# Feed-forward bias rows copied into PSUM by ScalarE instead of multiplied in by TensorE, with new step orders

**Trace summary.** One profiled execution on the slowest core, in us unless ns is written; L12 is line 12 of the kernel. 1 busy time (PEld: TensorE's weight loads), 2 busy tenths in 40 slices (PEclk: granted clock), 3 DMA queues, 4 the chain that ended last, 5 costly groups with the idle time before them and its releaser, 6 DMA issues.

```text
span 706.3 us, 10776 instructions
## 1 busy us (share of the span) xinstructions
PE 637.2 (90%) x3528; PEld 488.9 (69%) x3528; DVE 579.8 (82%) x1395; ACT 501.9 (71%) x1046; POOL 391.0 (55%) x364
## 2 busy tenths in 40 slices
PE   2899899999999999999998999999899999996840
PEld 2787777776778767767776787777677777764620
DVE  7647877986998689878978897998699899898792
ACT  3324348676778867896798679788977878598891
POOL 7325165748537644684376358467546715735533
PEclk9999999999999999999999999999999999998985
DMA  7834048325544734375256336454643544554362
GB/s 227 212 61 132 19 113 173 107 88 178 130 104 160 173 82 114 133 190 104 73 178 155 83 123 172 100 146 164 131 118 130 170 75 140 146 112 120 110 131 87
DMA packets 39694, 91.18 MB, mean 129 GB/s; under 512 B 10416, under 2 KB 11718, under 8 KB 39638
## 3 DMA queue, kind: packets, MB, share of 16 engines
q0 software_dynamic: 31392, 82.48, 44.3%
q1 hardware_dynamic: 8246, 8.02, 4.5%
HBM read 49.97 MB, written 20.99 MB: 100 GB/s over the span
## 4 chain that ended last, share of the span: by engine, by line
PE 35%; ACT 10%; DVE 4%; issue 2%; another core or an unknown queue 1%; POOL 0%; DVEq 0%; ACTq 0%; POOLq 0%
PE pP L921 27%; ACT squares L532 4%; ACT rows L551 2%; PE pT L973 2%; PE pF L1018 2%; PE pT L1007 2%; PE pF L1031 2%; ACT nT L560 1%; PE pF L1028 1%; ACT sd L524 1%; PE pS L980 1%; ACT rows L577 1%; DVE rows L856 1%; ACT L507 1%
## 5 line engine op out<-in xcount | busy, mean ns | idle before, releaser
L532 ACT ACTIVATE squares<-rows,nmean 125x512 bf16<-125x512 f32 x200 | 142.2, 715 | 22.1 <-DVE nmean L880 13.5
L391 POOL DMA_INDIRECT x_rows<-in_x_dram,node_idx x40 | 47.1, 1178 | 83.8 <-DVE rows L875 59.8
L395 POOL DMA_INDIRECT out_dram<-rows,node_idx x40 | 46.0, 1150 | 68.2 <-ACT rows L577 58.6
L856 DVE SCALAR_TENSOR_TENSOR rows<-pF,rows 125x512 f32<-125x512 f32 x80 | 52.1, 687 | 20.6 <-PE pF L1031 14.9
L395 POOL DMA_INDIRECT out_dram<-rows,edge_idx x40 | 44.1, 1104 | 44.5 <-ACT rows L577 31.9
L921 PE MATMUL pP<-xTd_hi,wq_hi 128*128 128x500 f32 x160 | 65.0, 406 | 2.7 <-DVE att L801 2.5
L921 PE MATMUL pP<-xTs_hi,wv_hi 128*128 128x500 f32 x160 | 66.7, 417 | 0.0
L921 PE MATMUL pP<-wo_hi,aT_hi 128*125 128x512 f32 x160 | 64.5, 403 | 1.2 <-DVE aT_lo L818 0.9
L391 POOL DMA_INDIRECT x_rows<-in_x_dram,edge_idx x40 | 46.3, 1157 | 30.9 <-DVE wo_lo L596 19.0
L921 PE MATMUL pP<-xTs_hi,wv_lo 128*128 128x500 f32 x160 | 63.0, 394 | 0.0
L921 PE MATMUL pP<-wo_lo,aT_hi 128*125 128x512 f32 x160 | 63.0, 394 | 0.0
(11 more groups left out here) (183 smaller groups left out, 1729.6 us busy)
## 6 DMA issues: line engine op xcount, KB each, us to landing
x_rows<-be_all POOLq DMA_DIRECT2D x40, 512.0 KB
dst_row<-in_dst_dram SPq DMA_DIRECT2D x9, 250.5 KB
q<-in_L_gnn_Wq_dram SPq DMA_DIRECT2D x1, 1024.0 KB, 5.6
rows<-in_L_gnn_Wk_dram SPq DMA_DIRECT2D x1, 1024.0 KB
rows<-in_L_gnn_Wv_dram SPq DMA_DIRECT2D x1, 1024.0 KB, 9.0
x_rows<-in_L_gnn_Wo_dram SPq DMA_DIRECT2D x8, 128.0 KB
xd<-in_x_dram,dst_idx POOLq DMA_INDIRECT x40
xs<-in_x_dram,src_idx POOLq DMA_INDIRECT x40
```

Source lines behind the costliest of these rows:

```text
L391: pool.indirect_dma_start(rows, None, x, bass.IndirectOffsetOnAxis(ap=table[:, column:column + 1].bitcast(U32), axis=0), bounds_check=N - ...
L395: pool.indirect_dma_start(out, bass.IndirectOffsetOnAxis(ap=table[:, column:column + 1].bitcast(U32), axis=0), rows, None, bounds_check=N ...
L532: ins = act.activation(squares[:, t, :], w[n][:, t, :], ACT.Square, bias=nmean[c][n][:, t:t + 1], accum_out=sq[c][n][:, t:t + 1])
L856: dve.scalar_tensor_tensor(w[n][:, t, :], pF[1 - t][0:R, :], 1.0, w[n][:, t, :], ALU.mult, ALU.add, accum_out=sums[2][n][:, t:t + 1]).then ...
```

**Old kernel.**

| what | before |
|---|---|
| time, median of 3 (lowest to highest) | 713.06 us (711.26 to 714.23) |
| profiled execution: its time, its span | 708.07 us, 706.3 us |
| TensorE products busy | 637.2 us (90% of the span) |
| TensorE weight loads busy | 488.9 us (69%) |
| VectorE busy | 579.8 us (82%) |
| ScalarE busy | 501.9 us (71%) |
| GpSimd busy | 391.0 us (55%) |
| granted TensorE clock, mean | 0.979 of full speed |

**Computes.**

```python
q = (h @ Wq).reshape(n, H, DK)
k = (h @ Wk).reshape(n, H, DK)
v = (h @ Wv).reshape(n, H, DK)
e = einsum('ehd,ehd->eh', k[src], q[dst]) / sqrt(DK)
ex = exp(e - segment_max(e, dst)[dst])
attn = ex / segment_sum(ex, dst)[dst]
o = segment_sum(attn[:, :, None] * v[src], dst).reshape(n, DM) @ Wo
x = _layernorm(h + o, ln1_g, ln1_b)
f = relu(x @ W1 + b1) @ W2 + b2
y = _layernorm(x + f, ln2_g, ln2_b)
out = _layernorm(h + y)
```

**Modification.** Per job, ScalarE now clears the hidden region of pF[0] and copies the bias rows (b2 + ln1_b, laid out on all partitions) into pF[1] in a step "seed", and copies them into pF[0] behind the ReLU. F1 and F2 add to what lies there; the two products with ones are gone. One step BITS at the start writes both banks once with TensorE, so that later products add. The bias rows come from a load of b2 and an accumulating DMA of ln1_b; the split into bf16 rows, its trip through DRAM and the tile of ln2_b are gone, and the addition of ln2_b to the rows (step "be") reads it from DRAM. All orders in PLAN are new; of the diff of PLAN, ScalarE's lines with the table functions are shown, with their middle-round keys as the third number.

```diff
-PERIOD = 7603
-SLOT_PERIOD = {"N0": 7603, "N1": 7596}
+PERIOD = 7684
+SLOT_PERIOD = {"N0": 7684, "N1": 7682}
...
-S 23436 65809 89612 89475 104368; LN 26844 66446 90261 89610 105566; XP 31203 66688 90540 89870 105727;
...
-<E0.z 101450 102182 102640 129861 259250; E1.sd 93982 98335 97581 121802 170134;
...
+S -1168 97413 136014 135812 147416; LN 26603 113388 136180 136311 151824; XP 29831 113404 136396 136433 155041;
...
+E1.sd 133115 144208 144278 169270 225406; E1.norm 142107 144622 144498 174546 228282;
...
         weighted scanned carried a_hi a_lo hx_done""".split()
         names += """st_done mv_done nm1 sq1 sd1 rs1 nb1_done n1_done turned nT_done h_filled h_done f_filled xr_done x2_done nm2 sq2 sd2 t_done rs2
-        y_done nm3 sq3 sd3 rs3 shifted rows_done last_rows_done""".split()
+        y_done nm3 sq3 sd3 rs3 shifted rows_done cleared seeded_0 seeded_1 last_rows_done""".split()
         names += [f"{what}_{slot}" for slot in SLOTS for what in ("x_loaded", "be_added", "out")]
...
                 sp.dma_start(g1_col[:, :], g1.rearrange("(k p) -> p k", p=P)).then_inc(s["w1_loaded"], 16)
                 sp.dma_start(be1_col[:, :], be1.rearrange("(k p) -> p k", p=P)).then_inc(s["w1_loaded"], 16)
-                sp.dma_start(bias_col[:, 0, :], b2.rearrange("(k p) -> p k", p=P)).then_inc(s["w1_loaded"], 16)
                 for h in range(2):
...
                 sp.dma_start(w2[DFF * h:DFF * h + DFF, :], W2).then_inc(s["w2_loaded"], 16)
             on.wait_ge("xs_loaded", 64)
-            for tile, vec in ((g1_all, g1), (be2_all, be2), (g2_all, g2)):
+            for tile, vec in ((g1_all, g1), (g2_all, g2)):
                 sp.dma_start(tile[:, :], to_all(vec, D)).then_inc(s["all_loaded"], 16)
+            sp.dma_start(bias_all[:, :], to_all(b2, D)).then_inc(s["b2_loaded"], 16)
             wo_rows = Wo.rearrange("(h m d) n -> h d m n", h=HEADS, m=KC)
             for h in range(HEADS):
                 sp.dma_start(stage["o"][HD * h:HD * h + HD, :, :], wo_rows[h]).then_inc(s["wo_loaded"], 16)
-            on.wait_ge("bias_zero", 1)
-            on.wait_ge("bias_steps", 6)
-            with nc.allow_non_contiguous_dma("short columns, once"):
-                sp.dma_start(bias_dram.rearrange("a (k p) -> p a k", p=P), bias_parts[:, :, :]).then_inc(s["bias_kept"], 16)
-            on.wait_ge("bias_kept", 16)
-            for h in range(2):
-                sp.dma_start(bias_b[DFF * h:DFF * h + 3, :], bias_dram).then_inc(s["bias_loaded"], 16)
             for i in range(1, ROUNDS):
...
                     for t in range(2):
                         gather(xr_wide[2 + n][:, t, :], edge_idx, 4 * i + 2 * n + t, f"x_loaded_E{n}")
+                elif step == "BIAS":
+                    on.wait_ge("b2_loaded", 16)
+                    pool.dma_start(bias_all[:, :], to_all(be1, D), accum_op=ALU.add).then_inc(s["bias_loaded"], 16)
                 elif step == "SAVE":
...
                     n = SLOTS.index(slot)
                     if what == "be":
-                        on.wait_ge("all_loaded", 48)
                         if slot[0] == "N":
                             on.wait_ge("n1_done", nth("act.norm", slot, i))
                         else:
                             on.wait_ge("hx_done", 4 * i + 2 * (n - 2) + 2)
-                        pool.dma_start(xr_wide[n], be2_all[:, :].rearrange("p (a d) -> p a d", a=1).broadcast_to([P, 2, D]),
+                        pool.dma_start(xr_wide[n], bass.AP(tensor=be2.tensor, offset=be2.offset, ap=[[0, P], [0, 2], [1, D]]),
                                        accum_op=ALU.add).then_inc(s[f"be_added_{slot}"], 16)
...
                         on.wait_ge("h_filled", nth("pe.F1", slot, i))
                         act.activation(hT[:, :], pF[0][:, 0:R], ACT.Relu, bias=b1_col[:, :]).then_inc(s["h_done"], 1)
+                        on.wait_ge("h_done", nth("act.F1", slot, i))
+                        act.activation(pF[0][0:R, :], bias_all[0:R, :], ACT.Copy).then_inc(s["seeded_1"], 1)
+                    elif what == "seed":
+                        on.wait_ge("bits_set", 1)
+                        on.wait_ge("bias_loaded", 16)
+                        before = job_before(i, slot)
+                        if before:
+                            on.wait_ge("x2_done", 2 * nth("dve.x2", before[1], before[0]))
+                        act.activation(pF[0][:, 0:R], ident[:, 0:R], ACT.Copy, scale=0.0).then_inc(s["cleared"], 1)
+                        act.activation(pF[1][0:R, :], bias_all[0:R, :], ACT.Copy).then_inc(s["seeded_0"], 1)
                     elif what == "sq":
...
                     dve.tensor_copy(fill_idx[0:R, :], pP[1][0:R, 0:CT]).then_inc(s["fill_kept"], 1)
                 elif step == "FW":
-                    on.wait_ge("w1_loaded", 96)
+                    on.wait_ge("w1_loaded", 80)
                     for k in range(KC):
                         dve.tensor_scalar(w1[:, k, :], w1_raw[:, k, :], g1_col[:, k:k + 1], None, ALU.mult).then_inc(s["w1_done"], 1)
                 elif step == "B1":
                     on.wait_ge("b1_folded", 1)
                     dve.tensor_tensor(b1_col[:, :], pF[0][:, 0:1], b1_col[:, :], ALU.add).then_inc(s["b1_done"], 1)
-                elif step == "BS":
-                    on.wait_ge("w1_loaded", 96)
-                    dve.tensor_tensor(bias_col[:, 0, :], bias_col[:, 0, :], be1_col[:, :], ALU.add).then_inc(s["bias_steps"], 1)
-                    for part in range(3):
-                        on.wait_ge("bias_steps", 2 * part + 1)
-                        dve.tensor_copy(bias_parts[:, part, :], bias_col[:, part % 2, :]).then_inc(s["bias_steps"], 1)
-                        if part < 2:
-                            on.wait_ge("bias_steps", 2 * part + 2)
-                            dve.tensor_tensor(bias_col[:, (part + 1) % 2, :], bias_col[:, part % 2, :], bias_parts[:, part, :],
-                                              ALU.subtract).then_inc(s["bias_steps"], 1)
                 elif step == "LQ":
...
                     on.wait_ge("carried", 4 * i + m - 1)
                     on.wait_ge("fill_written", 16)
-                    on.wait_ge("bias_kept", 16)
                     dve.tensor_tensor(att[:, m % 2, :], pP_of(i, f"V{m}")[:, 0:EG], ex[:, 1, :], ALU.mult).then_inc(s["weighted"], 1)
...
                     pe.matmul(pF[1][0:R, 301:302], below_f[0:R, 0:R], totals[1], start=True, stop=False)
                     pe.matmul(pF[1][0:R, 301:302], ones_f[0:R, 0:R], totals[0], start=False, stop=True).then_inc(s["row_done"], 1)
+                elif step == "BITS":
+                    on.wait_ge("b1_done", 1)
+                    on.wait_ge("row_kept", 1)
+                    for bank in pF:
+                        ins = pe.matmul(bank[:, :].rearrange("p (a d) -> p a d", a=KC), below[:, :],
+                                        below[:, :].rearrange("p (a d) -> p a d", a=1).broadcast_to([P, KC, P]), start=True, stop=True)
+                    ins.then_inc(s["bits_set"], 1)
                 elif step[:2] == "TX":
...
                     slot, what = step.split(".")
                     n = SLOTS.index(slot)
-                    before = job_before(i, slot)
                     if what == "T":
...
                     elif what == "F1":
                         on.wait_ge("w1_done", KC)
-                        on.wait_ge("b1_done", 1)
                         on.wait_ge("nT_done", 2 * nth("act.T", slot, i))
-                        if before:
-                            on.wait_ge("x2_done", 2 * nth("dve.x2", before[1], before[0]))
+                        on.wait_ge("cleared", nth("act.seed", slot, i))
                         for k in range(KC):
                             for t in range(2):
                                 ins = pe.matmul(pF[0][DFF * t:DFF * t + DFF, 0:R], w1[:, k, :], nT[:, k, R * t:R * t + R],
-                                                start=(k == 0), stop=(k == KC - 1))
+                                                start=False, stop=(k == KC - 1), skip_group_check=True)
                         ins.then_inc(s["h_filled"], 1)
                     elif what == "F2":
-                        on.wait_ge("ones_set", 1)
-                        on.wait_ge("bias_loaded", 32)
                         on.wait_ge("w2_loaded", 32)
-                        on.wait_ge("row_kept", 1)
-                        on.wait_ge("h_done", nth("act.F1", slot, i))
-                        for t in range(2):
-                            pe.matmul(pF[1 - t][0:R, :], ones_b[DFF * t:DFF * t + DFF, :], bias_b[DFF * t:DFF * t + DFF, :],
-                                      start=True, stop=False)
+                        on.wait_ge("seeded_0", nth("act.seed", slot, i))
+                        on.wait_ge("seeded_1", nth("act.F1", slot, i))
                         for t in range(2):
```

(121 more changed lines are left out.)

**Effect.** Run time went down by 1.8%.

The changed kernel takes 700.51 us (median of 8 runs, 698.31 to 703.06), the kernel before 713.67 us (median of 8, 711.26 to 714.23). The ratio is 0.9817, 95% interval 0.9798 to 0.9837: 13 us faster. The profiled execution of the kernel before was, at 708.07 us, 5 to 6 us quicker than its median, that of the changed kernel (699.96 us) was not; so the two traces show 8.1 us of the difference, and where the other runs of before lost the rest no trace here shows.

A forecast was written before the change was run, and what follows sets the result against it. TensorE was taken to bound roughly 75 to 600 us, with ScalarE and VectorE loaded in the last stretch. 14.6 us less, 4 back for waits, 5 back in the drain, start zero: about 6 us less, 707 us, range 697 to 718.

The forecast's parts named there:

- The largest step: Stretch from roughly 75 to 600 us: removed bias products save TensorE 0.43 us for each of about 34 jobs, 14.6 us.
- new waits: Second product waiting for the copy behind the ReLU, and less slack on ScalarE: 4 us given back.
- The table loads: Five middle rounds: three extra loads each, 19.2 us of ScalarE, vanish; net of 64 us copy work, ScalarE gains about 45 us.
- The drain: End of the kernel: last four or so jobs put 4 x 1.6 us on ScalarE, partly hidden by idle time; 5 us back.
- The price of a job: On ScalarE, a clear and two row copies per job: 1.6 us, 64 us in all.
- The start: Start-up: a DMA round trip goes and a broadcast add comes, counted as zero.
- The way to the other side: ScalarE blocks at each seed, delaying transposes and projections; TensorE gain lost, drain cost stays: about 719 us; slower had 0.23.
- the forecast's likeliest case: Whole kernel: faster, chance 0.54, about 6 us less, 707 us.

**Why the forecast of 707 us was right in its range and wrong in its reasons.**

**What made the kernel faster: the new orders of the steps, not the move of the bias.** With the new orders alone, bias still multiplied in by TensorE, the kernel took 698.6 us (713.6 before; ratio 0.979, interval 0.976 to 0.982), as little as the whole change (700.5 us, ratio 0.9817, interval 0.9798 to 0.9837). With the copies in the old orders it took 731.7 us. The forecast said faster and 697 to 718 us; that held, but by luck. It booked the whole gain to the move and no time to the orders. With the new orders in both kernels, the traces show that the move itself saved 2.0 us in the seven middle rounds, with 28 jobs (the forecast had 14.6 less 4 us for 34 jobs), and 6.0 us at the start (0 forecast), and cost 9.3 us in the drain (5 forecast): 1.3 us slower in all, which the times do not tell from nothing.

**The largest step failed: "the bias products off TensorE bring 34 x 0.43 = 14.6 us where TensorE sets the pace".** With the same new orders, the seven rounds that lie between the score product of round 2 and that of round 9 took 433.3 us with the bias products and 431.3 us without, 2.0 us less. First, the 0.43 us came from busy time. By the starts in the trace, from a bias product to the product after it, the 56 of the seven rounds held TensorE 7.5 us, not 56 x 17.2 / 80 = 12.0 us: each lasts 427 ns, but the next instruction starts 4 or 263 ns after it. Second, the products behind them took longer. The same line of the feed-forward, without and with the change, in nearly the same stretch (busy us, mean ns):

```profile
L1041 PE MATMUL pF<-w,hT 64*125 64x512 f32 x112 | 28.6, 589 | 0.0
```

```profile
L1027 PE MATMUL pF<-w,hT 64*125 64x512 f32 x108 | 30.4, 640 | 0.0
```

589 ns became 640 ns; by the starts, waits left out, these products (two to a job, two instructions each) took 3.0 us more in the seven rounds. Nearly all of it is at the first of the two, which held TensorE 0.43 us behind the bias products and 0.53 us without them; why, no run shows. Third, TensorE idled 3.2 us instead of 0.7 (the forecast allowed 4 us for new waits). 7.5 less 3.0 less 2.5 leaves 2.0 us.

**The table loads were seen, but booked at the wrong place.** The forecast noted that the new order moves a square root out from between the exponential, the logarithm and the second exponential, and that 15 loads, 19.2 us of ScalarE, vanish. It counted them as room for the copies and gave them no time of their own, since ScalarE was not the busiest engine. With the 15 loads put back into the new orders and nothing else changed, the five rounds that have them grew by 8.3 us (312.1 to 320.4 us) and the two rounds without stayed at 59.1 and 62.0 us; the kernel took 708.2 us (710.1 us before, on that chip). So loads of 1.28 us each cost 0.55 us each on an engine that was busy 330 of 433 us. What stands behind them in ScalarE's order reached TensorE late: with the loads put back it idled 7.4 us in the seven rounds instead of 0.7, of which 3.0 us for normalised rows and 1.5 us for transposes' buffers, and with the orders alone for neither. That is as much as 8.3 of the 10.5 us that the new orders won in these five rounds. It is a price in the new orders; that the loads cost the same in the old ones is not shown. The one run that moved the square root in the old orders brought in a larger wait (742 us). In the run with the loads put back, a load took 1283 ns; the one at 359.67 us began 0.02 us after the exponential ahead of it ended, and the next step began 0.02 us after its end. The Trainium skill, "ScalarE: Activation LUTs", section "What ACT_TABLE_LOAD costs", gives about 1283 ns for a load and about 1380 ns of drain beside it: the trace agrees with the first and shows no time for the second.

**The drain was under-priced: 5 us allowed, 9.3 us measured.** With the new orders the part behind the last round's score product took 96.6 us without and 105.9 us with the copies; with the old orders, 94.3 and 104.2 us. The price of a job was near (1.46 us for a clear and two copies, 1.6 us forecast); the number of jobs was not. In the trace of the changed kernel eight copies behind the ReLU, seven clears and seven copies into the other bank stand in the drain, 10.8 us, and not four jobs: those of the round before the last lie there too. ScalarE's busy time in the drain grew by 78.87 - 69.35 = 9.5 us. The second products of the feed-forward waited 11.3 us there for the copy behind the ReLU, beside 5.7 us for the ReLU itself with the orders alone. With copies of 16 columns instead of 512 (the bias left out of the others) ScalarE had 5.9 us less work in the drain, which was 5.3 us shorter. TensorE's granted clock in the drain was 0.73 of full speed on average beside 0.81. It stood at its lower level, 1.2 GHz, from 658.3 us to the end; TensorE had been busy 13.86 of the 17 us before that and was busy 11.30 of the 39.9 us behind it (with the orders alone it fell for good at 677.6 us, behind TensorE's last product). What this adds was not measured apart.

**The start was not zero: 6 us.** With the same new orders round 2's score product began at 167.0 us with the split and the trip of the bias rows through DRAM, and at 161.0 us without. The trace of the run with them has this wait of TensorE (us, times, longest):

```profile
PE pT L983 <- DMA xs<-in_x_dram,src_idx: 4.4, 1, 4.4
```

The gathered rows of the next round came late. The write of the bias rows to DRAM is 1,536 elements of two bytes, spread over partitions. It was issued at 41.90 us, and SyncE's next step, which waits for it, came at 59.17 us (start, length):

```profile
41.90 0.39 SPq L352 DMA_DIRECT2D bias_rows<-att  x1
59.17 2.03 SPq L355 DMA_DIRECT2D bias_b<-bias_rows  x2
```

The packets of two bytes were over by 43.8 us. The gathers, issued from 49.02 us on, then ran slowly; this is the traffic from 50 to 60 us with the trip, and then that of the changed kernel (last two columns DMA share and GB/s):

```profile
50.00:60.00 10.00, 9.28 (x48) 7.45 (x47) 8.19 (x14) 5.13 (x8) 7.51 (x8) 1.00 0.63 26
```

```profile
50.00:60.00 10.00, 9.71 (x50) 7.57 (x50) 7.68 (x14) 5.13 (x8) 7.87 (x8) 1.00 0.59 163
```

The DMA engines were 0.63 busy for 26 GB/s, beside 0.59 for 163 GB/s. Behind the wait the granted clock stood at its lower level, 1.2 GHz, from 66.7 to 70.1 us, after TensorE had been busy 0.50 of 4.7 us; 3.4 us at half speed are an estimated 1.7 us, which with the 4.4 us makes the 6 us. In the old orders the same write ran from 39.18 to 54.37 us and the gathers of these rows began only at 54.44 us: no such wait is there, and the same parts differ by 1.5 us only (164.5 and 163.0 us). That the write in flight slows the gathers was read from the traces (three runs in the new orders have it and a wait of 2.8 to 4.4 us, two lack it and the wait) and not tried apart. The Trainium skill, "DMA: Bandwidth & Descriptors", section "Rules for kernel authors", says that a last dimension that isn't contiguous lowers to one descriptor per element; the trace agrees, with 1,536 packets of two bytes.

**The way to the other side, "ScalarE blocks at each seed and the gain is lost, 719 us", is near to what happened in the old orders**: there the kernel took 731.7 us with the copies. The late work was not the transposes and projections that the forecast named, but the feed-forward: its second products waited 8.1 us for the copy behind the ReLU and its first ones 4.9 us for the seed. With the new orders the seven rounds have no such wait. So the forecast's likeliest case and its rival were both told for a move of work, and which of them came was settled by the orders.

What stays open: which moves of the new orders bring the 2.2 us left in the five rounds with loads, and why round 2 is 3.6 us shorter (it begins 2.5 us later). That the new orders put a product between the two halves of the feed-forward is not it at the two places that were tried: with these put back to the old order, the seven rounds took 434.0 us beside 433.3.

**What to carry to other kernels.**

Where a change brings new orders of the steps along with a move of work, take them apart before the gain is put down to the move: here the orders alone gave the whole gain (698.6 of 713.6 us), and the move alone, in the old orders, cost 18 us. A fixed cost on an engine with idle time, such as a table load, can still count if it stands on the chain that feeds the busy engine (8.3 us for 15 loads here); price it by putting it in again with no order touched, because moving its cause can make new waits (742 us here). Work that was moved to the loaded engine of the drain came back there nearly one for one (9.5 us of work, 9.3 us of time), and all jobs still in flight paid, not only those of the last round.

**What the runs showed of the hardware.**

- Two bias products of a job, 427 ns each in the profile, held TensorE 133 ns each by the starts: a product's length in the profile was three times what it held of the engine.
- The second feed-forward products took 589 ns each behind the bias products, and 640 ns on average in the same rounds without them.
- Fifteen table loads of 1.28 us, with 0.02 us on either side, cost 0.55 us each, though ScalarE was busy only 330 of 433 us.
- A write of 1,536 elements of two bytes from SBUF to DRAM had its packets over in 1 us (42.8 to 43.8 us), but the step that waits for it came 17 us after its issue. From 50 to 60 us the DMA engines were 0.63 busy for 26 GB/s, beside 0.59 for 163 GB/s in the kernel without that write.
